# A two-layer language model tower: scores of the second layer's heads two at a time, on the two 64-row halves of TensorE's array

## The chip, the cores and the metric

The kernel runs on one core of a Trainium2 chip. Every time is in microseconds of the device. The time of a kernel is the median of several executions; the profile comes from one further execution, whose own time stands beside its span.

## What is computed

Four sequences of 512 tokens go through an embedding (a table, time, pitch, velocity and duration codes) and two layers. `x` is kept transposed, 128 features on the partitions and 2048 tokens along the free axis. Cut to what matters:

```python
h = embed(x)                                    # 4 x 512 tokens, 128 features
h = h + attn0(layernorm(h))                     # 8 heads of 128, causal
h = h + ffn0(layernorm(h))                      # weights mixed from 8 sets by a gate, per sequence
h = h + attn1(layernorm(h), w_q, w_k, w_v, w_out, b_out)
h = h + experts(layernorm(h))                   # 64 experts, the 42 best of each token, softmax weights

def attn1(x, w_q, w_k, w_v, w_out, b_out):      # 8 heads of 64, not causal
    q, k, v = heads(x @ w_q), heads(x @ w_k), heads(x @ w_v)
    s = einsum('qhd,khd->qhk', q / sqrt(64), k)
    p = exp(s - max(s)); p = p / p.sum(-1)
    return concat(einsum('qhk,khf->qhf', p, v)) @ w_out + b_out
```

All matrix products are done to nearly float32: each operand is split in a high part (rounded to fp32r) and a low part (the rest), and three matmuls add high times high, high times low and low times high (`three`, L173 to L177).

## The kernel before

The program is written by hand for each engine, in program order, with semaphores. Its stages: embedding and first norm; attention, 64 heads (`NH`) in all, heads 0 to 31 of layer 1 and 32 to 63 of layer 2, eight for each of the four sequences; then a loop over the 64 experts. Everything between the attentions and beside them (the feed-forward of layer 1, the norms, the router of layer 2) is cut in small pieces that tables (`FFN`, `ROUTER`, `HEADS`, L222 to L228) place beside a given head's step, at "a", "b" or "c" of it; `beside` on each engine puts them there.

One head's keys and queries are folded in one matrix ahead of time (`heads`, L1190): M = Wq Wk^T / sqrt(d), 128x128, and values and output projection in another. A head n then takes four things, on five engines:

- `query(n)`: TensorE multiplies M with x to bank 0; ScalarE copies the high part (L616), VectorE subtracts for the low part (L1009).
- `scores(n, k)`, four times, once per chunk of 128 queries: three matmuls of 512 columns with all 128 rows (L1363, L1364, L1367), into bank 1 or 2 by turns. VectorE takes the maximum (`top`, L1023), ScalarE the exponential with its sum (`exps`, L626, its sum read out by a second instruction), VectorE inverts the sums (`over`, L1036). The division is three chunks on GpSimd (L406), the fourth on VectorE (`last_product`, L1042).
- `turn(m, k)`: four transposes of 128x128 (L1382) to bank 3 or 4 by turns; ScalarE copies the high part (`part`, L635), VectorE subtracts for the low part (`part`, L1030).
- `mix(m, k)`: three matmuls with the head's values, added up in the sequence's bank over all eight heads. `values(n)` makes the values, 256 columns at a time (ScalarE L612, VectorE L1004).

The steps overlap: in step n TensorE does the scores of head n, turns head n-1 and mixes head n-2:

```python
scores(n, 0); scores(n, 1)
mix(n - 2, 0); turn(n - 1, 0); mix(n - 2, 1); turn(n - 1, 1)
query(n + 1); scores(n, 2); beside(n, "a")
mix(n - 2, 2); turn(n - 1, 2)
scores(n, 3); values(n); beside(n, "b")
mix(n - 2, 3); turn(n - 1, 3); beside(n, "c")
```

Side work that the prediction names: the weights of layer 1's feed-forward are mixed by eight operations of VectorE per sequence (`modulate`, L875) in three steps; `hidden` is two copies on ScalarE for each quarter of the hidden layer (L539, L540), `down` twelve matmuls; the router picks the 22 experts to drop with rounds of `max` and `match_replace` (L926, L930) in one step, and the shares (`share`, L938 to L941) and their transpose (`turned`, L1278) follow in the next. An engine takes its instructions strictly in this order.

## Time and profile before

| | |
|---|---|
| median of 3 runs | 1429.86 us (1425.5 to 1430.58) |
| the profiled execution, its own time | 1433.83 us |
| its span, first to last instruction | 1432.0 us |
| TensorE busy | 1349.0 us, 94% |
| VectorE busy | 1231.0 us, 86% |
| ScalarE busy | 1004.8 us, 70% |
| GpSimd busy | 625.2 us, 44% |
| granted clock of TensorE, mean | 0.973 |

Busy time is the union of an engine's instructions. A matmul's duration runs to its modelled end and overlaps the next one's; the rate is read from the distance of the starts. In the rows, PE is TensorE, PEld its weight loads, DVE VectorE, ACT ScalarE, POOL GpSimd.

### The profile page before, as it was taken

How to read it: one execution, taken by the hardware profiler on the slowest of the kernel's cores; microseconds unless marked ns; L12 is line 12 of the kernel's file. 1: busy time of each engine (PE TensorE's matmuls, PEld its weight loads, DVE VectorE, ACT ScalarE, POOL GpSimd, SP SyncE). 2: the span in 40 equal slices, each digit the busy share in tenths (PEclk: the TensorE clock that was granted, in tenths of full speed). 3: DMA queues.
4: the chain of work that ended last, by engine and by line, in shares of the span. 5: the costliest groups of instructions: out<-in, count | busy, mean ns of one | idle time of the engine just before them, and what ended most of it. 6: DMA issues, size and time to landing. Idle time of an engine off the chain costs nothing.

```text
span 1432.0 us, 20362 instructions
## 1 busy us (share of the span) xinstructions
PE 1349.0 (94%) x6598; PEld 1102.3 (77%) x6598; DVE 1231.0 (86%) x1936; ACT 1004.8 (70%) x1595; POOL 625.2 (44%) x684
## 2 busy tenths in 40 slices
PE   5899889898998999998699999999999999999998
PEld 4688777786876878787478888888888888888886
DVE  5688868778788788888589999999999999999998
ACT  6676565565766667676467777777777777777776
POOL 0334345344454434242324555455554555445540
PEclk9899989899999999999799999999999999999999
DMA  5200000000000000000123323333233332233231
GB/s 173 89 1 1 1 1 1 1 19 15 8 1 8 2 1 1 1 1 1 39 80 128 130 110 110 111 133 122 110 110 118 137 111 110 110 128 128 110 139 59
DMA packets 22716, 95.17 MB, mean 66 GB/s; under 512 B 3008, under 2 KB 4544, under 8 KB 14272
## 3 DMA queue, kind: packets, MB, share of 16 engines
q1 hardware_dynamic: 22656, 94.42, 18.2%
q8 instruction: 32, 0.52, 0.1%
q14 instruction: 28, 0.23, 0.1%
HBM read 92.83 MB, written 1.57 MB: 66 GB/s over the span
## 4 chain that ended last, share of the span: by engine, by line
PE 78%; DVE 14%; ACT 4%; issue 2%; DMA 1%; POOL 0%; SPq 0%; DVEq 0%; ACTq 0%
PE banks L175 21%; PE banks L176 21%; PE banks L177 21%; PE banks L1382 5%; DVE arena_f L875 3%; DVE arena_f32r L1030 2%; PE banks L1367 2%; PE banks L1364 2%; PE banks L1363 2%; DVE banks L1021 2%; DVE small L1023 1%; DVE arena_f32r L1004 1%; DVE arena_f32r L1009 1%; ACT arena_f32r L635 1%; DMA arena_f<-in_a 1%
## 5 line engine op out<-in xcount | busy, mean ns | idle before, releaser
L1104 DVE TENSOR_TENSOR arena_f<-arena_f 128x1024 f32<-128x1024 f32 x256 | 351.3, 1372 | 29.6 <-DMA arena_f<-comb 15.0
L1100 DVE TENSOR_TENSOR arena_f32r<-arena_f,arena_f32r 128x1024 fp32r<-128x1024 f32 x256 | 346.8, 1355 | 14.5 <-ACT arena_f32r L672 9.2
L696 ACT ACTIVATE arena_f<-banks,arena_f 128x1024 f32<-128x1024 f32 x252 | 282.4, 1120 | 81.5 <-PE banks L177 81.5
L672 ACT ACTIVATE arena_f32r<-arena_f 128x1024 fp32r<-128x1024 f32 x256 | 272.8, 1066 | 77.6 <-PE banks L177 76.2
L421 POOL TENSOR_TENSOR arena_f32r<-arena_f,constants 128x256 fp32r<-128x256 f32 x128 | 169.1, 1321 | 345.1 <-DMA arena_f<-in_ew 327.4
L175 PE MATMUL banks<-arena_f32r 128*128 128x512 f32 (+3 forms) x784 | 313.6, 400 | 1.2 <-DVE arena_f32r L1100 1.1
L406 POOL TENSOR_TENSOR arena_f<-arena_f,small 128x512 f32<-128x512 f32 (+2 forms) x192 | 176.7, 935 | 303.8 <-DVE small L1036 303.8
L177 PE MATMUL banks<-arena_f32r 128*128 128x512 f32 (+3 forms) x784 | 301.5, 385 | 0.0
L176 PE MATMUL banks<-arena_f32r 128*128 128x512 f32 (+3 forms) x784 | 301.5, 385 | 0.0
L175 PE MATMUL banks<-normed_hi,arena_f32r 128*128 128x512 f32 x596 | 246.0, 413 | 6.6 <-ACT arena_f L677 5.7
L177 PE MATMUL banks<-normed_hi,arena_f32r 128*128 128x512 f32 x596 | 239.2, 401 | 0.0
L176 PE MATMUL banks<-normed_lo,arena_f32r 128*128 128x512 f32 x596 | 239.0, 401 | 0.0
L626 ACT ACTIVATE arena_f<-banks,small 128x512 f32<-128x512 f32 (+3 forms) x256 | 155.4, 607 | 118.2 <-DVE small L1021 57.4
L1030 DVE TENSOR_TENSOR arena_f32r<-banks,arena_f32r 128x512 fp32r<-128x512 f32 (+3 forms) x256 | 150.6, 589 | 51.2 <-ACT arena_f32r L635 46.2
L424 POOL TENSOR_TENSOR arena_f32r<-arena_f,arena_f32r 128x256 fp32r<-128x256 f32 x128 | 189.3, 1479 | 10.0
L635 ACT ACTIVATE arena_f32r<-banks 128x512 fp32r<-128x512 f32 (+3 forms) x256 | 131.9, 515 | 77.3 <-PE banks L1382 76.1
L175 PEld LDWEIGHTS banks<-arena_f32r 128*128 128x128 f32 x784 | 149.9, 191 | 35.5 <-issue 3.4
L176 PEld LDWEIGHTS banks<-arena_f32r 128*128 128x128 f32 x784 | 149.4, 191 | 31.4 <-issue 3.6
L177 PEld LDWEIGHTS banks<-arena_f32r 128*128 128x128 f32 x784 | 148.7, 190 | 28.9
L1382 PE MATMUL banks<-constants,arena_f 128*128 128x128 f32 x832 | 139.0, 282 | 33.2 <-DVE arena_f32r L1030 28.5
L1382 PEld LDWEIGHTS banks<-constants,arena_f 128*128 128x128 f32 x832 | 105.3, 144 | 65.2 <-issue 34.2
L175 PEld LDWEIGHTS banks<-normed_hi,arena_f32r 128*128 128x128 f32 x596 | 114.1, 191 | 30.5 <-ACT arena_f L677 6.5
(183 smaller groups left out, 1834.2 us busy)
## 6 DMA issues: line engine op xcount, KB each, us to landing
arena_f<-comb SPq DMA_DIRECT2D x63, 1024.0 KB, 4.8
arena_f<-in_ew SPq DMA_DIRECT2D x64, 257.0 KB, 2.7
arena_f<-in_ffn SPq DMA_DIRECT2D x1, 4630.5 KB, 14.0
arena_f<-in_a SPq DMA_DIRECT2D x1, 2048.0 KB, 11.7
arena_f<-in_tok SPq DMA_DIRECT2D x1, 1024.0 KB, 4.9
arena_f<-in_a SPq DMA_DIRECT2D x4, 256.0 KB, 7.4
out<-residual SPq DMA_DIRECT2D x2, 512.0 KB, 2.7
comb<-arena_f SPq DMA_DIRECT2D x1, 512.0 KB, 4.2
```

What stands on the lines that cost most here:

```text
L175: pe.matmul(o, w_hi, x_hi, start=start, stop=False, **kw)
L176: pe.matmul(o, w_hi, x_lo, start=False, stop=False, **kw)
L177: return pe.matmul(o, w_lo, x_hi, start=False, stop=stop, **kw)
L406: P.tensor_tensor(PB[i][:, k, 0:w], PB[i][:, k, 0:w], RDEN[:, 4 * i + k:4 * i + k + 1].to_broadcast([128, w]), ALU.mult)\
L421: P.tensor_tensor(WHI[i][:, c], WRAW[i][:, c], ONE.to_broadcast([128, 256]), ALU.mult)\
L424: P.tensor_tensor(WLO[i][:, c], WRAW[i][:, c], WHI[i][:, c].bitcast(F32), ALU.subtract)\
L672: A(HHI[k % 2], HG[k % 4], ACT.Copy).then_inc(s["hh"], 1)
L696: g = A(HG[k % 4], bank(4 + 2 * (k % 2), 2), ACT.Gelu, bias=WRAW[i][:, 512 + k // 2:513 + k // 2])
L1030: V.tensor_tensor(PTLO[k][:, lo:512], bank(3 + k % 2)[:, lo:512], PTHI[k][:, lo:512].bitcast(F32), ALU.subtract).then_inc(s["pt_lo"], 1)
L1100: V.tensor_tensor(HLO[k % 2], HG[k % 4], HHI[k % 2].bitcast(F32), ALU.subtract).then_inc(s["hl"], 1)
L1104: V.tensor_tensor(HG[k % 4], HG[k % 4], CB[i][:, 1024 * (k % 2):1024 * (k % 2) + 1024], ALU.mult)\
L1382: ins = pe.transpose(bank(3 + k % 2)[:, 128 * c:128 * (c + 1)], PB[m % 2][:, ORDER[l].index(c), 128 * j:128 * (j + 1)], ident)
```

## The change

Layer 2's attention no longer folds query and key matrices. For each pair of heads (2p, 2p+1) TensorE projects the keys of both (64 features each, one head on partitions 0 to 63, the other on 64 to 127) and then the queries of both, each as one `query` of three matmuls. The scores of one chunk are then computed for both heads: three matmuls of 64 rows for one head into bank 1 and three for the other into bank 2, taken in turns (`pair_scores`). A step of layer 2 holds two such calls, so again four score blocks: an even step does query chunks 0 and 1 of both heads of its pair, an odd step chunks 2 and 3. Head m can be turned only after both steps of its pair, so `turned_head` and `mixed_head` run two and three steps behind instead of one and two, the shares get twelve slots in place of eight, and one more step follows at the end. The order within a step changes on all engines (`pair_step`). In both versions GpSimd divides three blocks of a step and VectorE the fourth. `heads` now makes only the values' matrix on TensorE; the query and key weights are loaded as they are (`WQK`) and split. The router's first pieces stand one step later, the turning of its shares one place later, and head matrix 3 one step earlier. Some buffers of the expert loop have other addresses, and the loads of its first four weight sets wait for the last `modulate`. Layer 1 and the expert loop are otherwise the same.

```diff
+        def turned_head(n):
+
+            return n - 1 if n <= B * H else n - 2 if n >= B * H + 2 else NH
+
+        def mixed_head(n):
+
+            return n - 2 if n <= B * H + 1 else n - 3 if n >= B * H + 3 else NH
+
+        def place_of(m, j):
+
+            return m - m % 2 + j // 2, 2 * (j % 2) + m % 2
...
-        ROUTER = {"mean4": (1, "b"), "var4": (2, "b"), "spread4": (3, "b"), "logits": (5, "a"),
-                  "turned": (7, "b"), "first": (7, "c")}
-        HEADS = {0: (28, "a"), 1: (29, "b"), 2: (31, "b"), 3: (33, "b")}
+        ROUTER = {"mean4": (2, "b"), "var4": (3, "b"), "spread4": (4, "b"), "logits": (5, "a"),
+                  "turned": (7, "c"), "first": (8, "a")}
+        HEADS = {0: (28, "a"), 1: (29, "b"), 2: (31, "b"), 3: (32, "b")}
...
                 m = bank(5).rearrange("p (h w c) -> p h w c", h=2, w=2)
-                A(MNH[:, 2 * p:2 * p + 2, 0, :], m[:, :, 0, :], ACT.Copy, scale=1 / math.sqrt(DH1))
+                A(MNH[:, 2 * p, 0, :], WQK[p % 2][:, 0, :], ACT.Copy, scale=1 / math.sqrt(DH1))
+                A(MNH[:, 2 * p + 1, 0, :], WQK[p % 2][:, 1, :], ACT.Copy)
...
+            def pair_step(n):
+                first, m, before_m = n < NH, turned_head(n), turned_head(n - 1)
+                if n % 2 == 0:
+                    if first:
+                        top(n, 0)
+                        top(n, 1)
+                    if before_m < NH:
+                        part(before_m, 3)
...
+                    if m < NH:
+                        part(m, 0)
+                    if first:
+                        over(n, 0, 2)
+                    if m < NH:
+                        part(m, 1)
+                    if B * H < n <= NH:
+                        values(n - 2)
+                    if first:
+                        top(n, 2)
+                        top(n, 3)
+                    beside(n, "a")
+                    if m < NH:
+                        part(m, 2)
+                    if first:
+                        over(n, 2, 3)
+                        over(n, 3, 4)
+                        last_product(n)
+                    beside(n, "b")
+                    if B * H < n <= NH:
+                        values(n - 1)
+                    beside(n, "c")
...
-                if n > 1:
+                if n > B * H and n % 2:
+                    pe.wait_ge(s["q_lo"], n)
+                    if n == B * H + 1:
+                        pe.wait_ge(s["u_lo"], B * H)
+                elif n > B * H:
+                    pe.wait_ge(s["u_lo"], n - 2)
+                elif n > 1:
                     pe.wait_ge(s["u_lo"], n - 1)
...
+            def pair_scores(n, u):
+
+
+                j = 2 * (n % 2) + u
+                qs = slice(128 * j, 128 * (j + 1))
+                if n % 2 == 0 and u == 0:
+                    pe.wait_ge(s["q_hi"], n + 2)
+                for t, (q, k) in enumerate(((QHI[1], QHI[0]), (QHI[1], QLO[0]), (QLO[1], QHI[0]))):
+                    if n % 2 == 0 and u == 0 and t:
+                        pe.wait_ge(s["q_lo"], n + t)
+                    for i in range(2):
+                        rows = slice(64 * i, 64 * (i + 1))
+                        if t == 0:
+                            pe.wait_ge(s["exp"], 4 * n + 2 * u + i - 1)
+                        ins = pe.matmul(bank(1 + i), q[rows, qs], k[rows, :], start=t == 0, stop=t == 2)
+                        if t == 2:
+                            ins.then_inc(s["s_mm"], 1)
```

On TensorE the order of a step is now: `pair_scores(n, 0)`, mix 0, turn 0, mix 1, turn 1, (even: `values`), `pair_scores(n, 1)`, (odd: `query(n + 1)`), "a", mix 2, turn 2, (even: `values`), "b", (odd: `query(n + 2)`), mix 3, turn 3, "c". On ScalarE it is: two exponentials, copies 0 and 1, then (even) `values` or (odd) `query`, "a", two exponentials, copy 2, (even) `values`, "b", (odd) `query`, copy 3, "c".

Three places in the order of the instructions. First TensorE at the start of a step of layer 2; before, two score groups (L1363, L1364, L1367), one mixing (`three`) and four transposes:

```order
L1363 MATMUL banks<-normed_hi,arena_f32r 128x512
L1364 MATMUL banks<-normed_lo,arena_f32r 128x512
L1367 MATMUL banks<-normed_hi,arena_f32r 128x512
L1363 MATMUL banks<-normed_hi,arena_f32r 128x512
L1364 MATMUL banks<-normed_lo,arena_f32r 128x512
L1367 MATMUL banks<-normed_hi,arena_f32r 128x512
L175 MATMUL banks<-arena_f32r 128x512
L176 MATMUL banks<-arena_f32r 128x512
L177 MATMUL banks<-arena_f32r 128x512
L1382 MATMUL banks<-constants,arena_f 128x128 x4
```

and in the change (L1522 is `pair_scores`, the transposes are L1542), up to the second call of the step:

```order
L1522 MATMUL banks<-arena_f32r 128x512 x6
L176 MATMUL banks<-arena_f32r 128x512
L177 MATMUL banks<-arena_f32r 128x512
L178 MATMUL banks<-arena_f32r 128x512
L1542 MATMUL banks<-constants,arena_f 128x128 x4
L176 MATMUL banks<-arena_f32r 128x512
L177 MATMUL banks<-arena_f32r 128x512
L178 MATMUL banks<-arena_f32r 128x512
L1542 MATMUL banks<-constants,arena_f 128x128 x4
L1522 MATMUL banks<-arena_f32r 128x512 x6
```

The six score matmuls ahead of the first mixing are now of 64 rows, and the second call stands behind the second transposes.

VectorE in step 57, before, from the first maximum:

```order
L1023 TENSOR_REDUCE small<-banks 128x1
L1030 TENSOR_TENSOR arena_f32r<-banks,arena_f32r 128x512
L1023 TENSOR_REDUCE small<-banks 128x1
L1030 TENSOR_TENSOR arena_f32r<-banks,arena_f32r 128x512
L1036 RECIPROCAL small<-small 128x2
L1030 TENSOR_TENSOR arena_f32r<-banks,arena_f32r 128x512
L1009 TENSOR_TENSOR arena_f32r<-banks,arena_f32r 128x512
L1023 TENSOR_REDUCE small<-banks 128x1
L1030 TENSOR_TENSOR arena_f32r<-banks,arena_f32r 128x512
L1036 RECIPROCAL small<-small 128x1
L1023 TENSOR_REDUCE small<-banks 128x1
L1004 TENSOR_TENSOR arena_f32r<-banks,arena_f32r 128x512
```

and in the change (L1089 the maximum, L1096 the low part of a transposed chunk, L1103 the reciprocal, L1079 the low part of a projection, L1110 the product), the whole step:

```order
L1089 TENSOR_REDUCE small<-banks 128x1 x2
L1096 TENSOR_TENSOR arena_f32r<-banks,arena_f32r 128x512 x2
L1103 RECIPROCAL small<-small 128x2
L1096 TENSOR_TENSOR arena_f32r<-banks,arena_f32r 128x512
L1089 TENSOR_REDUCE small<-banks 128x1 x2
L1079 TENSOR_TENSOR arena_f32r<-banks,arena_f32r 128x512
L1096 TENSOR_TENSOR arena_f32r<-banks,arena_f32r 128x512
L1103 RECIPROCAL small<-small 128x1 x2
L1110 TENSOR_SCALAR arena_f<-arena_f,small 128x512
L1079 TENSOR_TENSOR arena_f32r<-banks,arena_f32r 128x512
```

Maxima, which stood apart with other work between them, now stand in twos.

ScalarE in step 57, before (L626 the exponential, L635 the copy of a transposed chunk, L616 the projection, L612 the values):

```order
L626 ACTIVATE arena_f,small<-banks,small 128x512
L635 ACTIVATE arena_f32r<-banks 128x512
L626 ACTIVATE arena_f,small<-banks,small 128x512
L635 ACTIVATE arena_f32r<-banks 128x512
L616 ACTIVATE arena_f32r<-banks 128x512
L635 ACTIVATE arena_f32r<-banks 128x512
L626 ACTIVATE arena_f,small<-banks,small 128x512
L612 ACTIVATE arena_f32r<-banks 128x512
L626 ACTIVATE arena_f,small<-banks,small 128x512
L635 ACTIVATE arena_f32r<-banks 128x512
```

and in the change (L647 the exponential, L656 the copy of a transposed chunk, L641 the projection; L589 is side work):

```order
L647 ACTIVATE arena_f,small<-banks,small 128x512 x2
L656 ACTIVATE arena_f32r<-banks 128x512 x2
L641 ACTIVATE arena_f32r<-banks 128x512
L589 ACTIVATE arena_f<-banks 128x512
L647 ACTIVATE arena_f,small<-banks,small 128x512 x2
L656 ACTIVATE arena_f32r<-banks 128x512
L641 ACTIVATE arena_f32r<-banks 128x512
L656 ACTIVATE arena_f32r<-banks 128x512
```

Two exponentials now stand ahead of each copy or two copies of a transposed chunk.

## Rows read from the trace of the kernel before

**Rows 1.** Stages by windows: busy time, instructions by engine, granted clock, DMA.
```profile
332.00:358.20 26.20, 20.59 (x102) 16.99 (x103) 22.79 (x38) 13.67 (x32) 10.73 (x20) 0.87 0.08 23
358.20:425.10 66.90, 66.60 (x368) 54.80 (x366) 53.86 (x105) 45.03 (x98) 32.56 (x49) 1.00 0.01 4
425.10:517.00 91.90, 86.25 (x467) 69.97 (x466) 77.66 (x177) 59.98 (x138) 41.07 (x71) 0.98 0.01 4
517.00:530.00 13.00, 9.57 (x49) 8.11 (x50) 9.15 (x20) 7.34 (x17) 4.78 (x12) 0.87 0.00 1
530.00:664.30 134.30, 131.56 (x742) 109.20 (x742) 114.45 (x259) 94.00 (x223) 52.99 (x70) 1.00 0.00 1
664.30:684.80 20.50, 16.92 (x89) 13.21 (x87) 14.91 (x59) 10.26 (x23) 3.08 (x3) 0.92 0.00 0
710.40:1432.00 721.60, 715.98 (x3056) 575.07 (x3056) 677.80 (x516) 555.20 (x508) 345.33 (x240) 0.99 0.32 116
```

**Rows 2.** One line: minimum, median, maximum duration in ns, first and last start.
```profile
L875 DVE SCALAR_TENSOR_TENSOR arena_f<-arena_f,small x32: 1278/1287/1755, 160.0 to 443.6; 128x1029 f32<-128x1029 f32 x32
```

**Rows 3.** Waits of TensorE from 329 to 685: total, times, longest.
```profile
PE banks L1278 <- DVE normed L853: 2.1, 1, 2.1
```

**Rows 4.** Timeline, TensorE, step 57: start, duration, engine, line, operation.
```profile
606.65 0.48 PE L1363 MATMUL banks<-normed_hi,arena_f32r 128*128 128x512 f32 x1
...
607.43 0.39 PE L1363 MATMUL banks<-normed_hi,arena_f32r 128*128 128x512 f32 x1
607.66 0.39 PE L1364 MATMUL banks<-normed_lo,arena_f32r 128*128 128x512 f32 x1
...
615.41 0.48 PE L1363 MATMUL banks<-normed_hi,arena_f32r 128*128 128x512 f32 x1
```

**Rows 5.** Timeline, TensorE, around the second head matrices of layer 2.
```profile
306.79 0.28 PE L176 MATMUL banks<-arena_f32r,normed_hi 128*128 128x256 f32 x1
306.90 0.28 PE L177 MATMUL banks<-arena_f32r,normed_lo 128*128 128x256 f32 x1
307.11 0.49 PE L1201 MATMUL banks<-arena_f 64*128 64x128 f32 x2
...
307.89 0.38 PE L1202 MATMUL banks<-arena_f 64*128 64x128 f32 x2
308.20 0.51 PE L175 MATMUL banks<-arena_f32r 128*128 128x512 f32 x1
308.54 0.39 PE L176 MATMUL banks<-arena_f32r 128*128 128x512 f32 x1
```

**Rows 6.** Timeline, VectorE, step 57.
```profile
607.13 0.16 DVE L1036 RECIPROCAL small<-small 128x1 f32<-128x1 f32 x1
607.33 0.49 DVE L1042 TENSOR_SCALAR arena_f<-arena_f,small 128x512 f32<-128x512 f32 x1
607.73 0.68 DVE L1023 TENSOR_REDUCE small<-banks 128x1 f32<-128x512 f32 x1
608.33 0.68 DVE L1030 TENSOR_TENSOR arena_f32r<-banks,arena_f32r 128x512 fp32r<-128x512 f32 x1
...
610.09 0.69 DVE L1030 TENSOR_TENSOR arena_f32r<-banks,arena_f32r 128x512 fp32r<-128x512 f32 x1 [0.49 <-ACT arena_f32r L635]
```

**Rows 7.** Timeline, ScalarE, step 57.
```profile
608.45 0.69 ACT L626 ACTIVATE arena_f<-banks,small 128x512 f32<-128x512 f32 x1 [0.39 <-DVE small L1023]
...
609.46 0.60 ACT L635 ACTIVATE arena_f32r<-banks 128x512 fp32r<-128x512 f32 x1 [0.23 <-PE banks L1382]
609.96 0.68 ACT L626 ACTIVATE arena_f<-banks,small 128x512 f32<-128x512 f32 x1
...
610.62 0.60 ACT L635 ACTIVATE arena_f32r<-banks 128x512 fp32r<-128x512 f32 x1
```

**Rows 8.** Timeline, VectorE, step 63: one round of picking drops.
```profile
671.24 0.61 DVE L926 MAX8 small<-arena_f 128x8 f32<-128x66 f32 x4
...
672.53 0.69 DVE L1004 TENSOR_TENSOR arena_f32r<-banks,arena_f32r 128x512 fp32r<-128x512 f32 x1
```

More of the change, by code:

```diff
@@ new lines, in exps, with part @@
+            def exps(n, k):
+                i, l = n % 2, layer(n)
+                w = seen(l, ORDER[l][k])
+                act.wait_ge(s["nmax"], 4 * n + k + 1)
+                A(shares_at(n, k)[:, 0:w], bank(SBANK[k])[:, 0:w], ACT.Exp, bias=NMAX[:, 4 * i + k:4 * i + k + 1],
+                  scale=-1.0 if l == 0 else 1.0, accum_out=DEN[:, 4 * i + k:4 * i + k + 1]).then_inc(s["exp"], 1)
+            def part(m, k):
+                l = layer(m)
+                lo = first_query(l, ORDER[l][k])
+                act.wait_ge(s["pt_mm"], 4 * m + k + 1)
+                if m:
+                    act.wait_ge(s["av"], 4 * m + k - 3)
+                A(PTHI[k][:, lo:512], bank(3 + k % 2)[:, lo:512], ACT.Copy).then_inc(s["pt_hi"], 1)
@@ L646, in step @@
+            def step(n):
+                exps(n, 0)
+                if n >= 1:
+                    part(n - 1, 0)
+                exps(n, 1)
+                if n >= 1:
+                    part(n - 1, 1)
+                query(n + 1)
                 beside(n, "a")
-                if second:
-                    part(2)
-                if first:
-                    exps(2)
+                if n >= 1:
+                    part(n - 1, 2)
+                exps(n, 2)
                 beside(n, "b")
-                if first:
-                    values(n)
-                    exps(3)
@@ L661, in _ @@
             query(0)
-            for n in range(NH + 1):
+            for n in range(B * H):
                 step(n)
+            act.wait_ge(s["side_read"], until("heads", 2))
+            for n in range(B * H, NH + 2):
+                pair_step(n)
             last = B - 1
@@ new lines, in part, with over @@
+            def part(m, k):
+                l = layer(m)
+                lo = first_query(l, ORDER[l][k])
+                dve.wait_ge(s["pt_hi"], 4 * m + k + 1)
+                V.tensor_tensor(PTLO[k][:, lo:512], bank(3 + k % 2)[:, lo:512],
+                                PTHI[k][:, lo:512].bitcast(F32), ALU.subtract).then_inc(s["pt_lo"], 1)
+            def over(n, lo, hi):
+                i = n % 2
+                dve.wait_ge(s["exp"], 4 * n + hi)
+                V.reciprocal(RDEN[:, 4 * i + lo:4 * i + hi], DEN[:, 4 * i + lo:4 * i + hi]).then_inc(s["rden"], 1)
@@ L1056, in step @@
-                if second:
+                    add_heads(batch(n) - 1)
+                top(n, 1)
+                if n >= 1:
                     part(n - 1, 0)
-                if first:
-                    over(0, 2)
-                if second:
+                over(n, 0, 2)
+                if n >= 1:
                     part(n - 1, 1)
-                if n + 1 < NH:
-                    query(n + 1)
-                if first:
-                    top(2)
+                query(n + 1)
+                top(n, 2)
@@ L1066, in step @@
                 beside(n, "a")
[L1067 removed]
+                if n >= 1:
                     part(n - 1, 2)
[L1069 to L1071 removed]
+                over(n, 2, 3)
+                top(n, 3)
                 beside(n, "b")
[L1073 to L1076 removed]
+                values(n)
+                over(n, 3, 4)
+                last_product(n)
@@ L1084, in _ @@
             gains()
-            for n in range(NH + 3):
+            for n in range(B * H):
                 step(n)
+            for n in range(B * H, NH + 4):
+                pair_step(n)
             last = B - 1
@@ L1414, in step @@
             def step(n):
-                first, second, third = n < NH, 1 <= n <= NH, 2 <= n <= NH + 1
-                if first:
-                    scores(n, 0)
-                    scores(n, 1)
-                if third:
+                scores(n, 0)
+                scores(n, 1)
+                if n >= 2:
                     mix(n - 2, 0)
-                if second:
+                if n >= 1:
                     turn(n - 1, 0)
-                if third:
+                if n >= 2:
                     mix(n - 2, 1)
-                if second:
+                if n >= 1:
@@ L1427, in step @@
                     turn(n - 1, 1)
-                if n + 1 < NH:
-                    query(n + 1)
-                if first:
-                    scores(n, 2)
+                query(n + 1)
+                scores(n, 2)
                 beside(n, "a")
-                if third:
+                if n >= 2:
                     mix(n - 2, 2)
-                if second:
+                if n >= 1:
                     turn(n - 1, 2)
-                if first:
-                    scores(n, 3)
-                    values(n)
+                scores(n, 3)
@@ L1449, in _ @@
             query(0)
-            for n in range(NH + 2):
+            for n in range(B * H):
                 step(n)
+            for n in range(B * H, NH + 3):
+                pair_step(n)
             def rise(m, k, i):
```

332 lines of the change are left out of this document (224 added, 108 removed).

## The prediction

> **What bounds the kernel now.** I read the stages by windows first. The expert loop after 710 us takes 721.6 us with TensorE 99% busy [rows 1]; the change reaches nothing in it but addresses. Layer 2's attention, heads 32 to 63, is the 332.3 us from 332.0 to 664.3, one head to a step, and then 20.5 us of draining. From 358.2 to 425.1 TensorE is busy 66.60 of 66.90 us, from 530.0 to 664.3 it is busy 131.56 of 134.30. VectorE is at 85% there (114.45), ScalarE at 70%. So most steps are bound by TensorE. The exceptions are the stretches 332.0 to 358.2 and 517.0 to 530.0, where TensorE waits and its granted clock is 0.87 [rows 1]: the mixing of layer 1's feed-forward weights (1.29 us a piece, five in the first stretch [rows 2]) holds VectorE, and in step 48 the transpose of the router's shares waits 2.1 us for VectorE [rows 3].
>
> Then the timeline of TensorE in step 57, which has hardly any side work: 8.76 us from 606.65 to 615.41, without idle, a 512-column matmul every 0.23 us and 0.78 us for the first score group of three [rows 4].
>
> **The change, part by part.**
>
> *Matmuls of the scores.* A step has 12 of 512 columns before and after, 2.8 us at 0.23. After, they go in six pairs, one head on rows 0 to 63, the other on rows 64 to 127, each into a bank of its own. If the halves overlap, a pair takes one matmul's 0.23 and the first of a call 0.11 more for its second weight load: 0.8 a call, 1.6 a step, 1.2 less. Matmuls of 256 columns already start 0.11 apart with a full weight load each [rows 5], so two loads fit under a pair (0.22 against 0.23). No row of this trace shows two halves at once. The bounds: full overlap, and none (2.8, no gain). I take overlap: the halves have different rows, weights and banks.
>
> *Changing the array's shape.* The only 64-row matmuls of the trace are the head matrices (L1201, L1202). Going in, the last full matmul starts at 306.90 and the next at 307.11: 0.21, where 0.11 is usual. Going out, 307.89 holds two passes 0.11 apart, the full one starts at 308.20 and its successor at 308.54, 0.34 instead of 0.23 [rows 5]. About 0.2 us is lost per change. The Trainium skill's page "TensorEngine Tiling (Array Packing)", section Tiling Modes, Key Properties, says that changing the mode drains TensorE, and speaks against putting pairs between full matmuls; by that rule, the trace agrees. Each of the two calls in a step has full matmuls and transposes on both sides: four changes, 0.8 us. About 0.2 is there already, since after four transposes the next matmul's weight load shows (0.78 less two of 0.23 leaves 0.32 for the first matmul [rows 4]). Net 0.6, so TensorE's step falls from 8.76 to about 8.15. If the changes cost nothing it would be 7.55.
>
> *Projections.* Query and key for two heads replace two products with the folded matrix: two groups of three either way. Head matrices: half the matmuls, two more small copies on ScalarE, one more on VectorE, four times: about 1 us spread over four steps with slack, nothing.
>
> *The order on the queues.* This is what decides. Both heads' scores come at once, so VectorE takes two maxima together, ScalarE two exponentials together, and only behind them ScalarE copies the transposed chunk for which VectorE waits. Prices: VectorE's 512-wide operations are 0.60 apart (0.68 when something waits for their end), the product 0.40, a reciprocal about 0.1 [rows 6]; on ScalarE the copy 0.50 apart and 0.60 long, the exponential with its accumulator 0.66; from a maximum's end to the exponential 0.04, from a copy's end to VectorE 0.03 [rows 7].
>
> An even step, from its first maximum at 0. VectorE: maxima 0 and 0.60, last step's fourth part 1.20, free 1.80. ScalarE: exponentials 0.72 and 1.38, copy 2.04 to 2.64. VectorE: part 2.67, reciprocal, part 3.35, values 3.95, maxima 4.55 and 5.15, free 5.75. ScalarE: exponentials 5.27 and 5.93, copy 6.59 to 7.19. VectorE: part 7.22, two reciprocals and the product until 8.5, values until **9.1**. It idles 0.87 and 1.47 in that, and no order of arrival changes it, as each engine takes its queue in order. TensorE, at 8.15, isn't late anywhere and ends 0.8 ahead. An odd step: the second maxima from 3.95, the next pair's query 5.15 behind them, ScalarE held to about 4.8 by its own copy of that projection (the pair starts only after 2.17, when both exponentials are out), so exponentials 4.80 and 5.46, copy 6.12, VectorE part 6.75, product until 8.0, and the second projection's low part to 8.7. The next pair's third matmuls wait for that: **9.2**, VectorE idle another 0.5. So a bare step goes from 8.76 to about 9.15: TensorE's saving is worth nothing there.
>
> *Side work.* On VectorE what stands at "a" falls into the idle 1.47 (even) or 0.9 (odd); what stands at "b" adds; at "c" of an odd step 0.5 is covered. ScalarE's work at "a" delays the exponentials and adds. Prices: mixing a weight set 1.2, a 512-wide operation 0.6, a round of the router's drops 1.3 (671.24 to 672.53 [rows 8]); smaller pieces are estimates from their width. Summed by stretch, against rows 1:
> - steps 32 and 33, 26.2: step 32 has three mixings (3.6), scale and head matrices, 12.4; step 33 has no transposes, as the first pair isn't complete: the lone maxima 3.2 and 3.8, mixing two, 10.0. 22.4, **-3.8**.
> - steps 34 to 39, 66.9: six at 9.15 make 54.9; hidden-layer copies 0.7 and 1.1, centring and scaling in four places 2.4, the down projection's 12 matmuls 2.8 less the 0.8 by which TensorE is ahead, 2.0, the gate 0.5, in 39 three mixings 3.6 less 0.9 less 0.5, variances 1.1. 64.9, **-2.0**.
> - steps 40 to 47, 91.9: eight at 9.15 make 73.2; five mixings 6.0 less 2.2; low weights 0.7; hidden copies 1.8; down 2.0; centring, scaling and residual 3.6; three rounds of picking the router's drops 3.9 less 0.9 less 0.5; ScalarE's softmax 0.8; variances and small ones 0.9. 89.3, **-2.6**.
> - step 48, 13.0: the shares (1.4) fall into "a" and their transpose now stands one place later: 9.8, **-3.2**.
> - steps 49 to 62, 134.3: 14 at 9.15 make 128.1; centring and scaling at "b" five times 3.0, drops and softmax once 3.4, small ones 1.5. 136.0, **+1.7**.
>
> *Ends.* At the start query 33 must be through before the first pair: +1.2. At the end each head is turned two and mixed three steps after its scores instead of one and two: step 64's transposes wait for VectorE's drops and GpSimd's product, and one more step of four mixings follows, 24.0 instead of 20.5: **+3.5**. Some 35 ns at each wait of VectorE for itself or another (607.29 to 607.33 [rows 6]) give +1.2. Sum: -3.8 -2.0 -2.6 -3.2 +1.7 +1.2 +3.5 +1.2 = **-4.0 us**. The profiled execution took 1433.83 us, span 1432.0; it would take 1429.8. It lies 4 us above the median of the three runs, 1429.86, so the median goes to **1426**.
>
> **The rivals.**
> - *VectorE's idle time is not added* (faster): ScalarE catches up more than the queue shows, and a step falls to TensorE's 8.15. For it: VectorE has only 6.7 us of work in a bare step, by rows 6. Against it: exponentials ahead of copies in one queue. It would give 14 x 0.9 = 13 us more in steps 49 to 62: 1413; with free mode changes a few us less.
> - *The chain is longer* (slower than before): the place is ScalarE's queue between the second maxima and the copy of the third transposed chunk. Anything late there (the projection's copy, softmax, relu copies, or TensorE's third transposes) lengthens VectorE's wait one for one. It decides from 0.13 us a step on (4 us over 31); at 0.4, two thirds of a copy, +12.4: 1438. For it: 23 of the 31 steps carry side work, and I placed each piece alone.
> - *The halves don't overlap* (slower): TensorE's step is 8.76 + 0.6 = 9.4, and its delay lies in the odd step's query chain: some 0.5 in 22 steps and 1.2 in nine whose side work is TensorE's, +22: 1448. This is also the case of the change not doing what it says. The Trainium skill's page "TensorE: Matmul & The Clock Gate", section Part 3, gives 3.07x for four row tiles, so not quite free overlap; no run here shows it, and 0.06 us more a pair would stay under the 9.15.
>
> **How the numbers follow.** About 0.5% (7 us) can be told from no change. My chain: 0.50, its own range 1417 to 1437, 0.18 of it faster by over 0.5% and 0.32 within. Idle time not added: 0.17, faster. Longer chain: 0.20, 0.12 slower and 0.08 within. No overlap: 0.13, slower. Together faster 0.35, same 0.40, slower 0.25. The range of 8 in 10 leaves out the fastest end of the second and most of the last case: 1411 to 1443.
>
> **What would show it.** In the changed profile: the 64-row matmuls in pairs starting nearly together and 0.23 apart (right) or each 0.23 after the other (wrong); TensorE idle 0.5 to 1 us in a bare step, where there was none; VectorE idle about 0.9 before the first and 1.5 before the third part, released by ScalarE's copy; steps 49 to 62 about 136 us; from the last scores to the loop some 4 us more; the loop unchanged at 721.6. Bare steps under 8.8 us or over 9.5 would make it wrong.

## The result, and the profile after

The changed kernel takes **1480.17 us** (median of 4 runs, 1477.98 to 1484.68); the kernel before took 1427.68 beside it (1424.88 to 1430.58). The ratio is 1.038, 95% interval 1.0353 to 1.0407: slower by 52.5 us, where 1426 and at most 1443 had been forecast.

The stages of the changed kernel, by windows with the same borders in the work as [rows 1] (columns: window, length, then busy time and instructions of TensorE, its weight loads, VectorE, ScalarE and GpSimd, granted clock, DMA share, GB/s):

```profile
333.00:359.50 26.50, 20.28 (x73) 13.56 (x74) 20.83 (x34) 10.64 (x27) 9.74 (x14) 0.63 0.00 1
359.50:437.90 78.40, 65.99 (x351) 48.05 (x351) 57.23 (x104) 44.52 (x98) 32.06 (x49) 0.94 0.00 1
437.90:542.20 104.30, 88.50 (x470) 64.31 (x469) 82.25 (x177) 60.09 (x138) 41.77 (x71) 0.93 0.04 11
542.20:554.50 12.30, 10.05 (x59) 7.63 (x58) 9.90 (x21) 7.37 (x16) 5.56 (x12) 0.87 0.00 0
554.50:707.40 152.90, 132.55 (x750) 96.15 (x751) 121.10 (x259) 91.93 (x223) 52.00 (x70) 0.97 0.00 1
707.40:732.00 24.60, 20.16 (x110) 15.94 (x109) 18.87 (x64) 13.18 (x28) 3.08 (x3) 0.86 0.00 1
```

The two profiled executions are 47.0 us apart (1480.87 and 1433.83), less than the medians, as the one before ran 6.2 us over its median; the stages account for the 47. The loss lies in layer 2's steps: 374.4 us against 332.3, +42.1. Draining is 24.6 us against 20.5, 4.1 more; all from the end of step 62 on is 771.7 us against 767.7, so what follows the draining is the same to 0.1 us. Before, TensorE was busy in all but 0.30 us of 358.20 to 425.10; now it idles 12.4 us in the same six steps (65.99 of 78.40). VectorE has more busy time than before (121.10 against 114.45 in the last stretch), with the same count of instructions (259). So single instructions of it have become longer. The line of its product in the kernel before, which does not stand among the rows of the prediction (minimum, median, maximum in ns, first and last start; layer 1's products are 128 columns wide, layer 2's 512):

```profile
L1042 DVE TENSOR_SCALAR arena_f<-arena_f,small x64: 285/486/1092, 55.2 to 673.3; 128x128 f32<-128x128 f32 x32, 128x512 f32<-128x512 f32 x32
```

Of its 32 products of layer 2, 26 take 0.48 or 0.49 us. In the changed kernel (L1110) each of the 32 takes 1.30 or 1.31. The timelines of VectorE and of GpSimd late in step 57 of the changed kernel (start, duration, engine, line, operation; in brackets the idle time ahead and what ended it) show what happens meanwhile:

```profile
651.78 0.69 DVE L1096 TENSOR_TENSOR arena_f32r<-banks,arena_f32r 128x512 fp32r<-128x512 f32 x1 [1.53 <-ACT arena_f32r L656]
652.39 0.21 DVE L1103 RECIPROCAL small<-small 128x1 f32<-128x1 f32 x2
652.64 1.31 DVE L1110 TENSOR_SCALAR arena_f<-arena_f,small 128x512 f32<-128x512 f32 x1
653.87 0.68 DVE L1079 TENSOR_TENSOR arena_f32r<-banks,arena_f32r 128x512 fp32r<-128x512 f32 x1
```

```profile
652.62 1.04 POOL L430 TENSOR_TENSOR arena_f<-arena_f,small 128x512 f32<-128x512 f32 x1 [2.63 <-DVE small L1103]
```

GpSimd's third product starts 0.02 us ahead of VectorE's, released by the third reciprocal; VectorE's product ends 0.29 us after GpSimd's. The next instruction starts 1.23 us after the product, 0.40 in [rows 6]. In the old step the third reciprocal lay one maximum and the values' low part ahead of the fourth; the change has put the two reciprocals side by side, and the products with them. The same clash stood in the old trace: the other six of the 32 products take 0.59 to 0.95 us, each beside a side operation of GpSimd. At 341.96 the product takes 0.94 us; GpSimd's operation ends at 342.63, the product at 342.90, 0.27 us behind it. The Trainium skill's page "SBUF — State Buffer", section Who interferes with whom, states this: GpSimd and VectorE share one pair of SBUF ports, which an instruction holds to its end, and among what takes it on VectorE are `tensor_scalar` in a two-port mode and operations with two SBUF inputs. By that rule the product waits for GpSimd's, the trace agrees, and 31 times 0.83 us would have been in the forecast.

The scores themselves do what the forecast asked for. TensorE around the second call of step 57:

```profile
646.95 0.96 PE L1522 MATMUL banks<-arena_f32r 64*128 64x512 f32 x6
647.84 0.50 PE L176 MATMUL banks<-normed_hi,arena_f32r 128*128 128x512 f32 x1
```

Six matmuls take 0.89 us from the first start to the next full matmul's; they start in pairs at 646.95, 647.28 and 647.52. Three full matmuls in turn took 0.78 before [rows 4].

### The profile page after: what moved, and what is told of

The parts are those of the page before. It is cut to its first block, busy times and chain, and to the rows that moved or that the text cites. A ratio compares the mean times of both kernels' runs of the same rounds, so it can differ in the third digit from the quotient of the medians.

```text
span 1479.1 us, 20328 instructions
## 1 busy us (share of the span) xinstructions
PE 1354.9 (92%) x6582; PEld 1075.2 (73%) x6582; DVE 1252.5 (85%) x1940; ACT 1002.8 (68%) x1599; POOL 630.6 (43%) x684
## 3 DMA queue, kind: packets, MB, share of 16 engines
HBM read 92.83 MB, written 1.57 MB: 64 GB/s over the span
## 4 chain that ended last, share of the span: by engine, by line
PE 70%; DVE 19%; ACT 7%; issue 2%; DMA 1%; POOL 0%; SPq 0%; DVEq 0%; ACTq 0%
PE banks L176 20%; PE banks L177 19%; PE banks L178 19%; DVE arena_f32r L1096 4%; PE banks L1542 4%; ACT arena_f L647 3%; DVE arena_f L1110 3%; PE banks L1522 2%; DVE arena_f L945 2%; DVE small L1089 2%; DVE banks L1087 2%; DVE arena_f32r L1074 1%; ACT arena_f32r L656 1%; DVE arena_f32r L1079 1%; ACT arena_f32r L641 1%
## 5 line engine op out<-in xcount | busy, mean ns | idle before, releaser
L1237 DVE TENSOR_TENSOR arena_f<-arena_f 128x1024 f32<-128x1024 f32 x256 | 352.6, 1378 | 26.4 <-DMA arena_f<-comb 11.8
L176 PE MATMUL banks<-arena_f32r 128*128 128x512 f32 (+3 forms) x784 | 320.9, 409 | 4.6 <-DVE normed L923 2.2
L445 POOL TENSOR_TENSOR arena_f32r<-arena_f,constants 128x256 fp32r<-128x256 f32 x128 | 172.7, 1349 | 344.2 <-DMA arena_f<-in_ew 326.4
L177 PE MATMUL banks<-arena_f32r 128*128 128x512 f32 (+3 forms) x784 | 305.3, 389 | 0.0
L178 PE MATMUL banks<-arena_f32r 128*128 128x512 f32 (+3 forms) x784 | 304.3, 388 | 0.0
L647 ACT ACTIVATE arena_f<-banks,small 128x512 f32<-128x512 f32 (+3 forms) x256 | 154.0, 605 | 157.4 <-DVE small L1089 96.7
L1096 DVE TENSOR_TENSOR arena_f32r<-banks,arena_f32r 128x512 fp32r<-128x512 f32 (+3 forms) x256 | 149.9, 587 | 77.7 <-ACT arena_f32r L656 74.0
L176 PEld LDWEIGHTS banks<-arena_f32r 128*128 128x128 f32 x784 | 152.0, 194 | 51.9 <-issue 16.5
L1542 PE MATMUL banks<-constants,arena_f 128*128 128x128 f32 x832 | 145.7, 292 | 40.0 <-DVE arena_f32r L1096 38.1
L177 PEld LDWEIGHTS banks<-arena_f32r 128*128 128x128 f32 x784 | 151.8, 194 | 29.2 <-issue 2.9
L178 PEld LDWEIGHTS banks<-arena_f32r 128*128 128x128 f32 x784 | 151.2, 193 | 29.6
L656 ACT ACTIVATE arena_f32r<-banks 128x512 fp32r<-128x512 f32 (+3 forms) x256 | 131.2, 516 | 59.4 <-PE banks L1542 58.6
L1542 PEld LDWEIGHTS banks<-constants,arena_f 128*128 128x128 f32 x832 | 108.6, 149 | 78.4 <-issue 28.8
```

The source lines that it names most:

```text
L176: pe.matmul(o, w_hi, x_hi, start=start, stop=False, **kw)
L177: pe.matmul(o, w_hi, x_lo, start=False, stop=False, **kw)
L178: return pe.matmul(o, w_lo, x_hi, start=False, stop=stop, **kw)
L647: A(shares_at(n, k)[:, 0:w], bank(SBANK[k])[:, 0:w], ACT.Exp, bias=NMAX[:, 4 * i + k:4 * i + k + 1], scale=-1.0 if l == 0 else 1.0, accum_ ...
L1096: V.tensor_tensor(PTLO[k][:, lo:512], bank(3 + k % 2)[:, lo:512], PTHI[k][:, lo:512].bitcast(F32), ALU.subtract).then_inc(s["pt_lo"], 1)
L1237: V.tensor_tensor(HG[k % 4], HG[k % 4], CB[i][:, 1024 * (k % 2):1024 * (k % 2) + 1024], ALU.mult)\
```

## The experiments

The theory after the result (A): VectorE's product is held off by GpSimd's and stands in the chain of VectorE. Rivals: (B) another chain covers it, (C) TensorE's own time bounds. As the runs went on, the question became what makes up the rest.

**The product ahead of the third reciprocal**, in both kinds of pair step; the two waits on the count of reciprocals are exchanged with it.

```diff
-                        over(n, 2, 3)
                         over(n, 3, 4)
                         last_product(n)
+                        over(n, 2, 3)
```

> Compared with the changed kernel (1480 us), VectorE takes the fourth chunk's reciprocal and its product ahead of the third chunk's reciprocal, so that the product no longer runs beside GpSimd's third product. Theory A (the product is held off by GpSimd's work: 1.31 us where it took 0.49 alone, and it stands in VectorE's chain): the product takes 0.5 us, a step without side work 0.8 us less, and the kernel 25 us less, about 1455 us; more than 25 if the late products also bring on the long waits of TensorE before its queries. Theory B (the product is slow for its own sake, or its length is covered by another chain, of ScalarE): the kernel stays within 6 us of 1480.

Measured: 1452.43 us, 27.7 less than the changed kernel (1.0176 of before, 1.0141 to 1.0211). VectorE, then GpSimd, in step 57:

```profile
629.07 0.48 DVE L1110 TENSOR_SCALAR arena_f<-arena_f,small 128x512 f32<-128x512 f32 x1
```

```profile
629.71 1.04 POOL L430 TENSOR_TENSOR arena_f<-arena_f,small 128x512 f32<-128x512 f32 x1 [3.21 <-DVE small L1103]
```

The same work in another order, and the product is back at 0.48 us; 21 of the steps 32 to 62 become 0.7 us shorter or more. Theory A holds and B falls. C can't be what made these 27.7 us, as TensorE's work is the same. But the kernel is still slower than the one before by 1.4 to 2.1%: the clash is half of the loss.

The clash doesn't vanish whole. GpSimd's third product now starts at the side work of the second place, and a VectorE operation of 4 columns that takes 0.17 us alone takes 1.05 in four of its eight places. In step 60, with GpSimd's product from 658.64 to 659.68:

```profile
658.65 1.05 DVE L913 TENSOR_SCALAR small<-small 128x4 int32<-128x4 int32 x1
```

Steps 52 and 60, which hold two of the four, are the only ones of 49 to 62 that don't become shorter.

**The product in another form**: both operands as tensors.

```diff
-                V.tensor_scalar(o, o, r, None, ALU.mult)
+                V.tensor_tensor(o, o, r.to_broadcast([128, w]), ALU.mult)
```

> The product stands where it stood, beside GpSimd's third product, but is written as a product of two tensors (the reciprocal broadcast along the row) instead of a tensor by a scalar. Theory A1 (only the form of two SBUF operands at the fast rate is held off by GpSimd): it takes 0.6 to 0.7 us, the kernel is 18 us faster than the changed one (1462). Theory A2 (whatever VectorE does in SBUF alone is held off while GpSimd computes): it stays at 1.2 to 1.6 us, the kernel at 1480 or some us more. Theory B: 0.7 us, and the kernel at 1480.

Measured: 1490.95 us (1.0453, 1.0417 to 1.0488), 10.8 more than the changed kernel. All 32 of them:

```profile
L1114 DVE TENSOR_TENSOR arena_f<-arena_f,small x32: 1570/1572/1578, 338.1 to 722.0; 128x512 f32<-128x512 f32 x32
```

That is GpSimd's 1.04 us and 0.53 more. A1 falls, since the form with two tensors is held off too, and the numbers are those of A2. But A2's words, whatever VectorE does in SBUF alone, are too wide. Parts and maxima, which read PSUM, keep their 0.67 to 0.69 us beside GpSimd, and so does what reads a single tensor in SBUF without being a product: a reduction of 256 columns takes 0.42 us alone and at 754.37 in the changed kernel, inside an operation of GpSimd from 754.01 to 754.80, and the router's `max` keeps 0.21. In these traces the operations held off are those of a tensor in SBUF by a scalar and those of two tensors in SBUF.

**The clash put into the kernel before**: GpSimd's third product of layer 2 waits for the step's last reciprocal.

```diff
-                    pool.wait_ge(s["rden"], 3 * n + max(k, 1))
+                    pool.wait_ge(s["rden"], 3 * n + (3 if l and k == 2 else max(k, 1)))
```

> The kernel before with one edit: in the second layer GpSimd's third product waits for the step's last reciprocal, and so starts with VectorE's product as it does in the changed kernel. Theory A: VectorE's product (0.49 us) takes 1.2 to 1.3 us in the second layer. VectorE has 1.5 us idle per step there and TensorE bounds it, so the time grows by less than the 25 us of the change: 0 to +10 us (1428 to 1438). Theory B: the product stays at 0.49 us and the time at 1428.

Measured: 1446.35 us (1.013, 1.0089 to 1.0172), 20.8 more than before. Each of layer 2's products takes 1.36 or 1.37 us. VectorE, then GpSimd, at the place of [rows 6]:

```profile
615.63 1.36 DVE L1042 TENSOR_SCALAR arena_f<-arena_f,small 128x512 f32<-128x512 f32 x1
```

```profile
615.68 1.04 POOL L406 TENSOR_TENSOR arena_f<-arena_f,small 128x512 f32<-128x512 f32 x1 [4.34 <-DVE small L1036]
```

The product is held off although its row starts 0.05 us ahead of GpSimd's. Theory A's price for the product holds, a little over its 1.2 to 1.3; that TensorE's bound would cover most of it does not: 21 us show in the time, where the 32 products have become 26 us longer. The third product itself is later here too, so the run does not part the two effects.

**The halves in turn**: the loop over the two heads outside, that over the three matmuls inside.

```diff
-                for t, (q, k) in enumerate(...):
-                    for i in range(2):
+                for i in range(2):
+                    for t, (q, k) in enumerate(...):
```

> The changed kernel with the two halves' score matmuls not alternating: one half's three, then the other's three. At most one pair of six overlaps, so a call takes 5 spacings instead of 3, +0.45 us each, +0.9 us a step. Theory A (VectorE's chain bounds the pair steps): the two maxima start apart and the second is late by 0.45 us at each of two places, part of it in VectorE's chain; +0.2 to +0.5 us a step, 1486 to 1495. Theory C (TensorE's own time bounds): +0.9 us a step, 1508. If the score's speed is worth nothing at all: 1480.

Measured: 1488.23 us (1.0436, 1.0397 to 1.0475), 8.1 more. The number falls into theory A's interval, but for another reason. In 49 of the 64 calls the halves still start in pairs, 0.01 us apart (643.319 and 643.329, then 643.656 and 643.666), although three of one head stand ahead of three of the other; such a call still takes 0.90 us. Step 57 takes 10.69 us in both kernels. The time is lost in even steps (52: 10.22 to 12.10; 62: 10.43 to 12.34), where the first head's third matmul waits for a query's low part and now keeps all three of the second head behind it. So the run does not test what non-overlapping halves would cost, and theory C is not tested by it.

**ScalarE's third copy between the third and fourth exponentials**, on top of the product ahead.

```diff
                     if first:
                         exps(n, 2)
-                        exps(n, 3)
                     if m < NH:
                         part(m, 2)
+                    if first:
+                        exps(n, 3)
```

> The kernel of the run with the product ahead (1452 us), and in a pair step ScalarE makes the third copy between the third and the fourth exponential instead of behind both. Theory D (after the product, what is left of the loss is the order of ScalarE's queue: VectorE waits 1.4 us in every step for the third copy behind two exponentials): VectorE's wait for the third copy falls by 0.6 us, the last reciprocals come 0.5 us earlier; 0.3 to 0.5 us a step, 1437 to 1443. Rival E (TensorE's queue is what is left): below 3 us, 1449 to 1452.

Measured: 1439.34 us (1.0081, 1.0055 to 1.0107), 13.1 less than without it. Theory D holds. VectorE's wait for the third copy in step 57 falls from 1.51 us to 0.86:

```profile
615.39 0.69 DVE L1098 TENSOR_TENSOR arena_f32r<-banks,arena_f32r 128x512 fp32r<-128x512 f32 x1 [0.86 <-ACT arena_f32r L656]
```

**Side work of the first place behind the exponentials**, first on ScalarE and TensorE (`beside(n, "a")` moved behind `exps(n, 3)` and behind `turn(m, 2)`), later on ScalarE alone in the kernel with four products on GpSimd.

> The kernel of the run with the product ahead (1452 us), and in a pair step ScalarE's side work of the first place stands behind the third and fourth exponentials instead of ahead of them, and TensorE's behind the third transposes. Theory F (side work on ScalarE delays the exponentials of the steps that have it, 2.0 us in step 35, and this is the part of the loss that steps without side work do not show): 1 to 2 us less in some six to eight steps, 1440 to 1446. Rival G (TensorE's waits for side work pay it back): within 4 us of 1452.

Measured: 1461.62 us (1.0234, 1.019 to 1.0279), 9.2 more.

> The first kernel of these, with ScalarE's side work of the first place behind the fourth exponential, TensorE's left where it is. Theory F (ScalarE's side work delays the exponentials): 4 to 8 us less than the first. Rival G (the side chain itself is late then, and TensorE waits for it): 0 to +9, as in the run where both were moved.

Measured: 1452.29 us (1.0192, 1.0162 to 1.0222), 22.5 more than its base. Theory F falls both times. Rival G has the direction, but not the size: it had put the first within 4 us of its base and the second at most 9 above. In the second of the two kernels ScalarE's squares are late for the variances on TensorE (waits of TensorE: total, times, longest; the base has 1.4 us of this wait):

```profile
PE banks L1352 <- ACT arena_f L537: 9.5, 5, 3.1
```

The tempting reading of the trace, three operations of ScalarE ahead of the exponentials in step 35 with VectorE idle 2.9 us, was wrong as a place to save: TensorE waits for that side work. The rest of the 22.5 us is not traced.

**All four products on GpSimd** in layer 2; the transposes wait for a fourth count of GpSimd.

```diff
-                for k in range(3):
+                for k in range(4 if l else 3):
...
                         over(n, 3, 4)
-                        last_product(n)
```

> The changed kernel (1480 us), but GpSimd makes the fourth product of the second layer's steps too, and VectorE none. Theory A (what the product and its being held off add to VectorE's chain is the loss): 1.2 us a step leave VectorE's chain, GpSimd has 4.2 us of products in a step of 10 us; at most -37 us, and at least the 28 us that the other order gave: 1443 to 1452. Rival H (GpSimd's fourth product is late for the transposes, or it holds off other work of VectorE): above 1455.

Measured: 1437.98 us (1.0069, 1.0038 to 1.01), 42.2 less than the changed kernel, a little more than the expected most; rival H falls. GpSimd's fourth product is not late (TensorE waits for GpSimd once in layer 2, 1.9 us), since the transposes that come first need the third. Against the kernel with the product ahead, 22 of the steps 32 to 62 are 0.5 to 0.9 us shorter: VectorE's chain bounded them, those with side work too.

> GpSimd makes all four products (1438 us by itself) and ScalarE the third copy between the third and the fourth exponential (13 us by itself). Theory D (the two waits are in one chain of VectorE and ScalarE and add): 1425 to 1430. Rival E (with the products gone TensorE's queue bounds the steps without side work, 9.3 us a step in both kernels, so that nothing is left to gain from VectorE): 1434 to 1438.

Measured: **1429.82 us** (1.0015, 0.9994 to 1.0036), no difference from before that can be told. The product's removal and the copy's place are worth 42.2 and 8.2 us; they nearly add (13.1 for the copy where the product was still there). Its steps 32 to 62, and all behind them:

```profile
326.60:654.10 327.50, 302.88 (x1696) 219.70 (x1697) 259.15 (x557) 213.18 (x502) 173.85 (x245) 0.96 0.01 4
654.10:1424.70 770.60, 750.85 (x3228) 601.04 (x3226) 707.02 (x630) 581.29 (x559) 366.61 (x274) 0.99 0.30 108
```

The pair steps are 4.8 us shorter than the old ones (332.3), the rest 2.9 us longer (767.7). But this execution is 7.3 us shorter than the one profiled before, where the medians don't differ, and 5.4 of the 7.3 lie ahead of step 32, in code that is the same. So no gain of the paired scores is shown beyond what one execution differs from the next; at best it is some 5 us, which the longer draining takes back in part.

The three together (four products, the copy, the late side work of both engines):

> The three together: all four products on GpSimd, the third copy between the exponentials, side work of the first place behind them. If the gains add (36, 12 and 8 us): 1424, about the kernel before. If TensorE's queue bounds once VectorE's chain is short: 1430 to 1445.

Measured: 1451.96 us (1.0153, 1.0116 to 1.0191), above both of its expectations, and the same as with ScalarE's side work alone late (1452.29). The gains don't add, as the late side work is a loss.

**The next pair's second query ahead of the side work of the second place**, on all engines, odd steps:

> The last kernel, and in odd steps all engines take the next pair's second query ahead of the side work of the second place instead of behind it. Theory I (in the changed kernel TensorE waits 39 us in all, 25 times, for VectorE's low query part ahead of a pair's scores, and VectorE's side work ahead of that part is a cause): 0.5 to 1 us in each odd step that has such work, some 8 steps: 4 to 8 us less than the last kernel. If these waits only absorb what is late anyway: within 2 us of it.

Measured: 1436.19 us (1.0054, 1.0032 to 1.0076), 6.4 more than its base. Theory I falls, and the number lies outside its rival's 2 us too; what the 6.4 us are is not shown. That the 39 us of waits were where lateness from elsewhere ended is seen in the base itself: with the products gone and the copy moved they are 5.1 us in 10 places there, though nobody had touched the order of the queries, and 4.7 us in this run.

**The kernel before with four products on GpSimd** (the same two edits there):

> The kernel before, but GpSimd makes the fourth product of the second layer's steps too. It tells how much of the time with four products on GpSimd comes from the pairs. TensorE bounds most of the old steps and VectorE has 1.5 us idle in them: 1424 to 1430 (no change). If VectorE's product mattered in the old steps as well: 1415 to 1422, and the pairs are then slower by the difference to 1438.

Measured: 1428.76 us (1.0017, 0.9996 to 1.0038): the old steps gain nothing from it. VectorE's product was covered there, alone.

**The mixings narrowed**, to see whether side work is dearer in the pair steps.

```diff
+                c = slice(0, 16) if b == 3 or (b == 2 and e >= 3) else slice(0, 1029)
```

> Left out: the mixing of layer 1's feed-forward weights in the 13 places that lie in layer 2's steps (five in steps 32 and 33, eight in 39 to 41) works on 16 columns instead of 1029, so the weights of half the sequences are wrong. Kernel before. VectorE's work falls by 13 x 1.2 = 15.6 us; part of it was hidden by TensorE's bound. Expected 8 to 12 us less: 1416 to 1420.

Measured: 1414.28 us (0.9911, 0.9886 to 0.9935), 13.2 less than before, a little more than expected.

> The same left out, in the kernel with the product ahead (1452 us). Theory J (side work costs more in the pair steps than in the old ones, since VectorE stands in the chain there): 14 to 18 us less, 1434 to 1438, several us more than the same edit gives the kernel before. Theory K (the pair steps are longer by a constant, whatever the side work): the same gain as in the kernel before, 1440 to 1444.

Measured: 1442.56 us (1.011, 1.0083 to 1.0137), 9.9 less than its base. Theory J falls and K's interval holds; the pair steps gain 3.3 us less than the old ones. The difference lies in step 32: without its three mixings it went from 12.0 to 8.4 us in the kernel before and stayed at 14.7 in the other. There TensorE is at the lower level of its clock and busy 11.8 of the 14.7 us (granted clock 0.50 in the narrowed kernel too); that this is what fills the step is a reading, as no run has it at the higher level. Step 32, of the changed kernel and then of the kernel before:

```profile
333.00:347.60 14.60, 11.84 (x43) 8.29 (x43) 11.08 (x19) 5.71 (x16) 4.60 (x10) 0.50 0.01 2
```

```profile
332.00:344.00 12.00, 8.57 (x50) 7.05 (x50) 11.15 (x19) 6.09 (x15) 6.65 (x16) 1.00 0.00 1
```

A granted clock of 0.50 is 1.2 GHz. In the 12 us ahead TensorE was busy 9.13 us, at the same place before the change 11.15.

## Why the prediction was wrong

Two parts of the sum failed, each by about half of the 54 us between 1426 and 1480: the product in VectorE's chain, and the stretches with side work. Without the first the kernel takes 1452.43 us, still slower than before and still outside 1411 to 1443.

Step by step:
- *Scores.* The halves overlap; a call takes 0.89 us with its way in and out. Right in kind.
- *Shape changes.* Priced at 0.6 us a step net of what was there. From the first scores of step 57 to those of step 63, where the kernel with four products and the copy moved has TensorE without idle time, the score groups take 10.9 us of TensorE where they took 17.7 (summed from the distances of the starts), the other matmuls and the transposes 43.0 where they took 37.9. That is 1.13 us a step saved for 1.2 and 0.86 lost for 0.6: 0.28 a step is left. The Trainium skill's page "TensorEngine Tiling (Array Packing)", section Tiling Modes, Key Properties, states the draining; the advice against pairs between full matmuls is the prediction's own conclusion from it.
- *The chain of VectorE.* **This step failed, in the term "the product 0.40".** It measured 1.23. The row for 0.40 shows a product with GpSimd idle; the change itself moves it beside GpSimd's third product, and the prediction followed each engine's queue without asking who works beside whom. 31 times 0.83 us is 25.7; exchanging two places gave back 27.7. Added to the forecast's -4.0, that term alone would have turned its sign.
- *Waits for the third copy.* Near. The forecast had VectorE idle 1.47 us in an even step and 0.9 in an odd one; step 58 has 1.40, and the odd steps 51, 53, 59 and 61 have 1.03 to 1.05. Step 57, with its 1.53 and 1.51, has a copy of side work ahead of its exponentials. Bare even steps were put at 9.1; step 58 takes 9.13 us with the product ahead and 9.95 without, above the 9.5 that was to make the forecast wrong.
- *Side work.* **This step failed too.** With the product ahead the steps 32 to 62 still take 347.0 us, against 322.4 of the stretches and 1.2 for waits: 23.4 too few. By stretch it is 27.1 for 22.4 (32 and 33), 72.8 for 64.9, 95.3 for 89.3, 10.9 for 9.8 and 140.9 for 136.0. The prediction let side work fall into VectorE's idle time and paid TensorE's saving out. Two pieces can be read from the trace: step 32 takes 14.7 us for 12.4, with the granted clock at 0.51; and VectorE's side operations are held off by GpSimd by some 7 us in all, against 1.4 before, 3.5 of it in the four operations of 1.05 us. The narrowed mixings show that mixing as such is no dearer than before. Against the old kernel the steps 34 to 47 are 9.3 us longer and 49 to 62 6.6, unevenly: step 62 is 0.5 shorter, step 55 1.3 longer. That 22 steps become shorter when the product leaves VectorE says that this chain bounds most of them. What makes up the rest of the 23.4 no run parts.
- *Ends.* Draining +4.1 for +3.5. The start shows +1.0 for +1.2, which is no evidence: the first maximum of step 32 lies between 325.7 and 333.1 us in kernels whose layer 1 is the same.

Of the rivals, "the chain is longer" named the direction and VectorE's chain, with too small a price (+12.4) and the place on ScalarE's queue, where only 8 to 13 us lie; GpSimd is in none of them. "Idle time not added" and "the halves don't overlap" did not happen. The steps from 1480.2 down to 1429.8 are 27.7 for the clash, 14.5 for the rest of the product's time and 8.2 for the copy's place. They are differences of four kernels in a row and so close by themselves; another order of the edits gives other shares (13.1 for the copy). No run has the paired scores without the new order of the queues, or the reverse.

## What to carry to other kernels

When a change moves instructions, lay the engines' new orders side by side and ask for each operation of VectorE on a tensor in SBUF by a scalar, or on two tensors in SBUF, what GpSimd does at that moment; a duration read from a row holds only for the company it was read in, and the maximum in a line's row (1092 beside a median of 486) tells that there is another. Moving one such operation away can put GpSimd beside the next. Two heads at a time save TensorE little here (0.28 us a step) and tie the three engines to a rhythm of scores, maxima, exponentials and copies that leaves waits; such a layout wants the queues interleaved first. And a long wait before an operation can be the sink of lateness and no source: of five edits to the queues, the three that went for the longest visible waits of side work and queries cost 6 to 22 us.

## Not expected of the hardware

- Two matmul groups on the two 64-row halves overlap even when all three of one are issued ahead of the other's: starts 0.01 us apart, where alternating them gave 0.003. The two closing matmuls come last, 0.01 us apart, so the second head's first starts ahead of the first head's third, which stands before it in the program.
- VectorE's product in SBUF takes 0.49 us alone, 1.31 beside GpSimd's product of 1.04, and 1.57 in the form with two tensors. GpSimd's product keeps its 1.04 us, also where VectorE's row starts 0.05 us ahead of it.
- After a wait of TensorE of 2.88 us in the first scores of step 56 (first row), the granted clock is 0.50 for 4 us, and a matmul of 512 columns starts every 0.43 us instead of 0.23 (windows below: stretch, length, busy times, clock):

```profile
631.17 0.79 PE L1522 MATMUL banks<-arena_f32r 64*128 64x512 f32 x2 [2.88 <-DVE arena_f32r L1079]
...
632.48 0.63 PE L177 MATMUL banks<-arena_f32r 128*128 128x512 f32 x1
632.91 0.63 PE L178 MATMUL banks<-arena_f32r 128*128 128x512 f32 x1
```

```profile
632.00:636.00 4.00, 4.00 (x13) 3.21 (x14) 2.97 (x10) 1.98 (x5) 0.10 (x1) 0.50 0.02 4
```

So this wait cost more than its length. The clock's share of the loss was not measured by itself.
